# A two-layer graph network with expert layers: the node stage of layer 0, the experts' results and the table of layer 1 written anew

## The chip, the cores and the metric

The kernel runs as one launch on one core of a Trainium2 chip. The metric is device time in microseconds. The engines are TensorE (PE), VectorE (DVE), ScalarE (ACT), GpSimd (POOL) and SyncE (SP), which issues most of the DMA transfers.

## The reference

6250 nodes carry 256 values each, and 106250 edges (loops included) are sorted by their target. Four steps follow, each added to x:

```python
x = x + gnn0(layernorm(x), dist, src, dst)   # 4 heads of 64
x = x + ffn0(layernorm(x))                   # 8 experts, the 2 best of each token
x = x + gnn1(layernorm(x), src, dst)         # 8 heads of 32, elu
x = x + ffn1(layernorm(x))                   # 8 experts, 2 chosen once for all tokens
```

A graph step projects the rows, takes a softmax over the edges of each target and sums the weighted source rows: out = sum(e * row) / sum(e). ffn0 normalises its input again, with its own gamma and beta, forms logits, takes the two best of eight experts for each token with a softmax of the two, and adds w1 * y1 + w2 * y2, where an expert is gelu(x W1 + b1) W2 + b2 with 256, 512 and 256 values. All is float32.

## The kernel before

The program is a row of stages; at the end of each, `stage` clears its semaphores and all engines meet at a barrier. In order of time: `begin` (table of layer 0, in groups of four blocks of 128 rows), `edges` of layer 0, `nodes` of layer 0 (L1247), `route` (L1661), `experts` (L1774), `reload` (L516), `table` of layer 1 (L589), `edges` of layer 1, `nodes` of layer 1, and `ffn1`.

`nodes` takes the edge sums from `k.acc`, which holds them transposed: 256 features on partitions in two halves, nodes along the row, with the four heads' denominators in a third part. It works in ten batches of five blocks of 125 nodes (TB = 125, BATCH = 5, ROWS = 625). Per batch VectorE inverts 4 x 625 denominators (L1506); TensorE spreads each over its head's features (L1417); VectorE multiplies (L1486); TensorE transposes to rows (L1424); VectorE adds x (L1492). For layer 0 two layer norms follow, each with statistics (L547), aggregation (L555), a root on ScalarE and a normalisation (L569). The rows are transposed back (L1448), scaled on ScalarE (L1372), and multiplied with the router (L1454). VectorE picks the two best experts; TensorE counts, by matmuls with a triangle and with ones (L1461 and L1463), how many earlier tokens chose each; and VectorE makes the place of each token in its expert's region (L1626 to L1647). POOL then writes the normalised row to both places of the array `xs`, by one indirect DMA for each of the ten columns of 125 places (L1392), and waits until all have landed before it takes the next batch:

```python
pool.wait_ge(S("rows"), i * 2 + (1 + u))
nc.gpsimd.indirect_dma_start(
    k.xs, bass.IndirectOffsetOnAxis(ap=rows[:, u, b, j:j + 1].bitcast(U32), axis=0),
    y[:, u, b, :], None).then_inc(S("sent"), 16)
pool.wait_ge(S("sent"), (i * 2 + (1 + u)) * SENT)
```

The list of steps in `turn` of VectorE (functions `other` and `route`) sets the order: steps of the next batch's messages and of the previous batch's routing stand between those of this batch's norms.

`route` turns the counts into tiles of 256 rows of one expert, at most NT = 56, writes zeros behind each region's end, clears `k.acc` on POOL, and computes `slots`, the row of `ys` at which each token will find each of its two results (the operations at L1767 to the end of the function). `experts` handles the 56 tiles in loops of two: SP loads 256 rows of `xs`; TensorE transposes them; VectorE scales and splits them in a high and a low part (L1949 to L1956); POOL forms the low part of the first weights (L1859) and copies a bias (L1855); TensorE multiplies up (L1881), ScalarE applies gelu (L1923), TensorE multiplies down (L1891); VectorE evicts with the bias (L1962); SP stores the tile to `ys`, in the order of experts.

`reload` reads six lists for the edges. `table` of layer 1 takes ten batches of 625 rows: SP loads x (L626), POOL gathers both results of each token from `ys` by 100 indirect DMAs (L737), VectorE adds them with the shares of the softmax (L671) and normalises, TensorE transposes and projects (L714), SP stores the sum, the table rows and three bf16 parts of the targets' scores, `edst` (L635), the last in rows of 48 bytes.

## Time and profile before

| what | value |
|---|---|
| median of three runs | 3887.84 us (3886.29 to 3889.30) |
| profiled execution | 3886.04 us, span 3884.3 us |
| PE, DVE, ACT, POOL busy over the span | 81%, 69%, 59%, 56% |
| begin; edges of layer 0 | 0 to 112.5; to 1223.3 us |
| nodes of layer 0 | 1223.3 to 1516.9 us |
| route | to 1546.7 us |
| experts | to 1936.3 us |
| reload and table 1 | to 2211.8 us |
| edges of layer 1; nodes of layer 1; ffn1 | to 3350; to 3546; to 3884 us |

The ends of stages are read from the timeline, at the barriers. The shares over the whole span say little here, as each stage has another limit; the tables by stage are the thing to read. In a row of windows, PEclk is the granted clock of TensorE: 1.00 is the higher of its levels (2.4 GHz) and 0.50 the lower (1.2 GHz). The engine name SPq stands for SP's issue of a transfer; its time is how long SP was held by it.

### The profile page before, as it was taken

How to read it: one execution, taken by the hardware profiler on the slowest of the kernel's cores; microseconds unless marked ns; L12 is line 12 of the kernel's file. 1: busy time of each engine (PE TensorE's matmuls, PEld its weight loads, DVE VectorE, ACT ScalarE, POOL GpSimd, SP SyncE). 2: the span in 40 equal slices, each digit the busy share in tenths (PEclk: the TensorE clock that was granted, in tenths of full speed). 3: DMA queues.
4: the chain of work that ended last, by engine and by line, in shares of the span. 5: the costliest groups of instructions: out<-in, count | busy, mean ns of one | idle time of the engine just before them, and what ended most of it. 6: DMA issues, size and time to landing. Idle time of an engine off the chain costs nothing. (4 is left out here: it accounts for less than half of the span.)

```text
span 3884.3 us, 84992 instructions
## 1 busy us (share of the span) xinstructions
PE 3161.9 (81%) x23048; PEld 2387.6 (61%) x23049; DVE 2695.9 (69%) x8344; ACT 2300.7 (59%) x8770; POOL 2163.1 (56%) x2184
## 2 busy tenths in 40 slices
PE   6499999999997781999833279999899899763998
PEld 5366666666665661999822156666666666542998
DVE  5477877887787774444333268888888888885777
ACT  3376766776664121444311168988888888532775
POOL 3677777777771345333265377777777777022000
PEclk9698989998988555999956679999999999755999
DMA  7655555555553332222245455555555554132222
GB/s 169 140 139 135 135 139 137 134 137 138 138 126 117 114 103 71 80 78 78 81 116 139 119 146 144 143 144 136 143 142 139 143 138 128 45 105 85 59 66 67
DMA packets 550602, 459.72 MB, mean 118 GB/s; under 512 B 329673, under 2 KB 474203, under 8 KB 550225
## 3 DMA queue, kind: packets, MB, share of 16 engines
q0 software_dynamic: 105536, 249.16, 23.7%
q1 hardware_dynamic: 444689, 206.25, 21.0%
q8 instruction: 149, 2.44, 0.3%
q14 instruction: 228, 1.87, 0.2%
HBM read 378.65 MB, written 76.21 MB: 117 GB/s over the span
## 5 line engine op out<-in xcount | busy, mean ns | idle before, releaser
L853 POOL DMA_INDIRECT e1g<-rows,srcE x832 | 838.8, 1008 | 262.5 <-issue 249.4
L1120 DVE TENSOR_TENSOR acc<-acc,ps 128x384 f32 x1664 | 901.6, 542 | 119.2 <-PE ps L1145 81.4
L853 POOL DMA_INDIRECT e0g<-rows,srcE x832 | 815.5, 980 | 261.2 <-issue 249.1
L1132 ACT ACTIVATE e1msg<-e1g,e1wt 128x32 f32<-128x32 f32 x4160 | 904.1, 306 | 55.4 <-PE ps L1145 50.5
L1132 ACT ACTIVATE e0msg<-e0g,e0wd 128x64 f32<-128x64 f32 x2704 | 687.8, 334 | 81.3 <-PE ps L1145 69.6
L1144 PE MATMUL ps<-e1onehot,e1msg 128*128 128x128 f32 x3328 | 594.1, 303 | 70.6 <-DVE e1msg L1094 35.5
L1144 PE MATMUL ps<-e0onehot,e0msg 128*128 128x128 f32 x3328 | 627.2, 314 | 7.5 <-DVE acc L1120 1.3
L1144 PEld LDWEIGHTS ps<-e1onehot,e1msg 128*128 128x128 f32 x3328 | 453.8, 198 | 178.1 <-DVE acc L1120 103.4
L1144 PEld LDWEIGHTS ps<-e0onehot,e0msg 128*128 128x128 f32 x3328 | 467.1, 203 | 117.2 <-issue 62.2
L1145 PE MATMUL ps<-e0onehot,e0wt 128*4 128x128 f32 x1664 | 335.8, 285 | 0.0
L1145 PE MATMUL ps<-e1onehot,e1wt 128*8 128x128 f32 x1664 | 334.0, 284 | 0.0
L1091 DVE TENSOR_SCALAR e1onehot<-iota_b,e1relc 128x128 f32<-128x128 bf16 x832 | 251.8, 303 | 0.0
L1091 DVE TENSOR_SCALAR e0onehot<-iota_b,e0relc 128x128 f32<-128x128 bf16 x832 | 251.2, 302 | 0.0
L1392 POOL DMA_INDIRECT xs<-n0y,n0rows x100 | 118.1, 1181 | 168.4 <-issue 103.6
L1891 PE MATMUL ps<-f0w,ex_hT 128*128 x896 | 202.3, 379 | 0.0
L1923 ACT ACTIVATE ex_hT<-ps,ex_b1s 128x256 f32<-128x256 f32 x224 | 94.1, 471 | 151.0 <-PE ps L1881 150.9
L1891 PEld LDWEIGHTS ps<-f0w,ex_hT 128*128 128x128 f32 x896 | 166.1, 190 | 20.3
L1881 PE MATMUL ps<-ex_xp,ex_w1p 128*128 128x256 f32 x1344 | 172.3, 284 | 2.4 <-DVE ex_xp L1956 2.4
L1962 DVE TENSOR_TENSOR ex_out<-ps,ex_b 128x512 f32<-128x512 f32 x56 | 38.7, 692 | 188.4 <-PE ps L1891 188.4
L1881 PEld LDWEIGHTS ps<-ex_xp,ex_w1p 128*128 128x128 f32 x1344 | 162.3, 190 | 2.9 <-DVE ex_xp L1956 2.8
L1859 POOL TENSOR_TENSOR ex_w1p<-f0w,ex_w1p 128x1024 fp32r<-128x1024 f32 x56 | 132.7, 2370 | 40.4 <-ACT ex_w1p L1915 40.4
L706 PE MATMUL ps<-ident,tab1xn 125*128 125x125 f32 x100 | 26.2, 380 | 157.9 <-DVE tab1xn L569 157.9
(346 smaller groups left out, 5224.6 us busy)
## 6 DMA issues: line engine op xcount, KB each, us to landing
e0relrow<-rel_rows SPq DMA_DIRECT2D x52, 512.0 KB
e1relrow<-rel_rows SPq DMA_DIRECT2D x52, 512.0 KB
ex_xs<-xs SPq DMA_DIRECT2D x56, 256.0 KB
ys<-ex_out SPq DMA_DIRECT2D x56, 256.0 KB
e0g<-rows,srcE POOLq DMA_INDIRECT x832
e0edw<-edst SPq DMA_DIRECT2D x832, 3.0 KB
e1g<-rows,srcE POOLq DMA_INDIRECT x832
e1edw<-edst SPq DMA_DIRECT2D x832, 6.0 KB
```

What stands on the lines that cost most here:

```text
L853: nc.gpsimd.indirect_dma_start(g[:, u, j, :], None, k.rows, bass.IndirectOffsetOnAxis(ap=row, axis=0),).then_inc(S(f"gathered{u}"), 16)
L1091: nc.vector.tensor_scalar(onehot[:, j % NSLOT, :], k.iota_b[:, :], relc[:, u, j:j + 1], None, ALU.is_equal).then_inc(S("onehot"), 1)
L1120: nc.vector.tensor_tensor(window, window, aggr[j % NSLOT], ALU.add).then_inc(S("added"), 1)
L1132: last = nc.scalar.activation(msg[:, j % NSLOT, h * DH:(h + 1) * DH], g[:, u, j, h * DH:(h + 1) * DH], ACT.Copy, scale=weight(u, j)[:, h, :])
L1144: nc.tensor.matmul(aggr[q][:, s, :], msg[:, q, s * P:(s + 1) * P], onehot[:, q, :], start=True, stop=True)
L1145: nc.tensor.matmul(aggr[q][0:H, KD, :], hj(wt[:, u, :])[:, :, j], onehot[:, q, :], start=True, stop=True).then_inc(S("summed"), 1)
L1392: nc.gpsimd.indirect_dma_start(k.xs, bass.IndirectOffsetOnAxis(ap=rows[:, u, b, j:j + 1].bitcast(U32), axis=0), y[:, u, b, :], None).then_ ...
L1859: nc.gpsimd.tensor_tensor(w1p[:, q, 1, :, :], mine, w1p[:, q, 0, :, :], ALU.subtract).then_inc(S("w1p"), 1)
L1881: last = nc.tensor.matmul(psH[q][c], w1p[:, q, v, h, c * P:(c + 1) * P], xp[:, q, w, h, :], start=(h == 0 and m == 0), stop=(h == KD - 1 a ...
L1891: last = nc.tensor.matmul(psY[q][:, s, :], hT[:, q, c, s * P:(s + 1) * P], k.w2[:, bass.ds(e, 1), c, :].rearrange("p o n -> p (o n)"), sta ...
L1923: last = nc.scalar.activation(hT[:, q, c, :], psH[q][c], ACT.Gelu, bias=b1s[:, q, c:c + 1])
L1962: nc.vector.tensor_tensor(out[:, q, :, :], psY[q], b2[:, bass.ds(e, 1), :].to_broadcast([P, SUB, D]), ALU.add).then_inc(S("evicted"), 1)
```

## The change

Nodes of layer 0 have a function of their own, `nodes0`; `nodes` still serves layer 1. It takes twelve groups of four blocks of 128 rows and a tail of 106. TensorE transposes a block's sums and its denominators to rows; VectorE inverts 128 x 4 denominators and, for each head, divides and adds x in one operation. One norm stands for two: its root is taken of (1 + eps) var + eps^2. ScalarE makes a second copy of the normalised rows, and each copy gets one more value, its destination: 1 + token for the first choice, 1 + N + token for the second. So rows of `xs` have 257 values. Places that no token takes are filled by `route` with rows whose destination lies behind all tokens. POOL's scatters go on without a wait for landing, up to three groups deep.

In `experts` each tile's destinations are copied out by VectorE, and POOL stores the result by two indirect DMAs of 128 rows to `yab`, where the first result of token n stands in row 1 + n and the second in row 1 + N + n. The loops are written out. `route` no longer computes `slots`. `table1` replaces `reload` and `table` for layer 1: blocks of 128 rows, four groups in flight, three plain loads a group (x and both parts of `yab`) in place of the gathers; the six lists of `reload` are loaded behind the first four groups.

Rows of the instruction order show the change at two places. First TensorE in the node stage of layer 0, from the middle of a batch to its logits; `acc` holds the sums, `n0onT` the divided ones, `n0y` the normalised rows, `n0wr` the router. Before:

```order
L1417 MATMUL ps<-n0rden,n0spread 128x125 x2
L1424 MATMUL ps<-ident,n0onT 125x128 x4
L1417 MATMUL ps<-n0rden,n0spread 128x125 x4
L1424 MATMUL ps<-ident,n0onT 125x128 x2
...
L1448 MATMUL ps<-ident,n0y 128x125 x10
L1454 MATMUL ps<-n0wr,n0yt 125x8 x10
```

and now, one group:

```order
L1345 MATMUL ps<-ident,acc 128x128 x2
L1346 MATMUL ps<-ident,acc 128x4
L1355 MATMUL ps<-ident,n0y 128x128 x8
L1365 MATMUL ps<-n0wr,n0yt 128x8 x8
L1345 MATMUL ps<-ident,acc 128x128 x2
L1346 MATMUL ps<-ident,acc 128x4
L1371 MATMUL ps<-n0both,n0before 128x40
L1374 MATMUL ps<-n0both,n0ones 128x32
L1374 MATMUL ps<-n0both,n0ones 128x24
L1374 MATMUL ps<-n0both,n0ones 128x16
L1374 MATMUL ps<-n0both,n0ones 128x8
```

The spreads are gone. Three blocks of the next group are turned in ahead of this group's rows, the fourth behind its logits, and the count of the group before comes last. The second place is POOL in the experts stage (`ex_w1p` the split weights, `ex_out` the evicted tile). Before, two tiles:

```order
L1855 ISA
L1855 COPY ex_b1s<-ex_b 128x4
L1859 ISA
L1859 TENSOR_TENSOR ex_w1p<-f0w,ex_w1p 128x1024
L1853 REGISTER_ALU
L1855 ISA
L1855 COPY ex_b1s<-ex_b 128x4
L1859 ISA
L1859 TENSOR_TENSOR ex_w1p<-f0w,ex_w1p 128x1024
```

and now:

```order
L2197 ISA
L2197 COPY ex_b1s<-ex_b 128x4
L2201 ISA
L2201 TENSOR_TENSOR ex_w1p<-f0w,ex_w1p 128x1024
L2185 DMA yab<-ex_out,ex_dest 12757x256 x2
L2197 ISA
L2197 COPY ex_b1s<-ex_b 128x4
L2201 ISA
L2201 TENSOR_TENSOR ex_w1p<-f0w,ex_w1p 128x1024
```

The two scatters of tile t - 2 stand between the weights of tile t and those of tile t + 1.

The diff, cut to its core. The buffers and what is called:

```diff
-        k.xs = k.dram("xs", [E * REGION, D])
-        k.ys = k.dram("ys", [NT * ROWS_OF_TILE, D])
+        k.xs = k.dram("xs", [E * REGION, D + 1])
+        k.yab = k.dram("yab", [1 + 2 * N + ROWS_OF_TILE, D])
...
-                k.run = k.sb("run", [TB, 1, E])
-                k.iota8 = k.sb("iota8", [TB, E])
-                k.zero = k.sb("zero", [P, 1, D])
-                k.stage(nodes, 0, a["x"], k.x1)
...
+                k.iota8 = k.sb("iota8", [P, E])
+                k.blank = k.sb("blank", [P, SUB, D + 1])
+                k.stage(nodes0)
...
-            k.stage(reload)
-            k.stage(table, 1, k.x1, a["L1_gnn_W"], a["att1"])
+            k.stage(table1)
```

`nodes0`, new:

```diff
+def nodes0(k):
...
+                for g in range(NGRP):
+                    keep(g)
+                    if g + X0RING < NGRP:
+                        sp.wait_ge(S("y"), first_block[g + 1])
+                        sp.wait_ge(S(f"kept{g % X0RING}"), 16 * (g // X0RING + 1))
+                        load(g + X0RING)
...
+                    for h in range(KD):
+                        nc.tensor.transpose(psX[m % 3][0:n, h * P:(h + 1) * P], k.acc[:, h, row:row + n], k.ident[:, :])
+                    nc.tensor.transpose(psX[m % 3][0:n, D:D + H], k.acc[0:H, KD, row:row + n], k.ident[0:H, 0:H]).then_inc(S("turned_in"), 1)
...
+                for g in range(NGRP):
+                    ahead = range(len(sizes[g + 1])) if g + 1 < NGRP else []
+                    for b in ahead[:3]:
+                        turn_in(g + 1, b)
+                    for b in range(len(sizes[g])):
+                        turn_back(g, b)
+                    logit(g)
+                    for b in ahead[3:]:
+                        turn_in(g + 1, b)
+                    if g:
+                        count(g - 1)
+                count(NGRP - 1)
...
+                    act.wait_ge(S("var"), g + 1)
+                    nc.scalar.activation(mv[0:n, u, 0:nb, 1:2], mv[0:n, u, 0:nb, 1:2], ACT.Sqrt, bias=eps2[0:n, :], scale=1.0 + EPS).then_inc(S("root"), 1)
...
+                            nc.scalar.copy(y[0:n, uy, 0:nb, :, D], dest[0:n, first_block[g]:first_block[g] + nb, :]).then_inc(S("dest"), 1)
+                        nc.scalar.copy(y[0:n, uy, b, 1, 0:D], y[0:n, uy, b, 0, 0:D]).then_inc(S("y_again"), 1)
+                        act.wait_ge(S("yt_ps"), m + 1)
...
+                for g in range(NGRP):
+                    uy = g % Y0RING
+                    pool.wait_ge(S("rows"), g + 1)
+                    pool.wait_ge(S("y_again"), first_block[g + 1])
+                    pool.wait_ge(S("dest"), g + 1)
...
+                                k.xs, bass.IndirectOffsetOnAxis(ap=rows[0:n, uy, b, j:j + 1].bitcast(U32), axis=0),
+                                y[0:n, uy, b, j, :], None).then_inc(S(f"sent{uy}"), 16)
+                for g in range(NGRP - Y0RING, NGRP):
+                    pool.wait_ge(S(f"sent{g % Y0RING}"), sent_upto(g))
...
+                    for h in range(H):
+                        mine = xb[0:n, u, b, h * DH:(h + 1) * DH]
+                        last = nc.vector.scalar_tensor_tensor(mine, psX[m % 3][0:n, h * DH:(h + 1) * DH], rd[0:n, m % 4, h:h + 1], mine, ALU.mult, ALU.add)
...
+                    if g >= Y0RING:
+                        dve.wait_ge(S(f"sent{uy}"), sent_upto(g - Y0RING))
+                    dve.sem_inc(S("pause"), 1)
+                    for b in range(nb):
+                        nc.vector.tensor_scalar(y[0:n, uy, b, 0, 0:D], xb[0:n, u, b, :], mv[0:n, u, b, 0:1], mv[0:n, u, b, 1:2],
+                                                ALU.subtract, ALU.mult).then_inc(S("y"), 1)
+
...
+                for g in range(NGRP):
+                    normalise(g)
+                    routing = route_steps(g - 1) if g else []
+                    ahead = node_steps(g + 1) if g + 1 < NGRP else []
+                    for steps in ahead:
+                        for step in steps:
+                            step()
+                        for step in routing[:1]:
+                            step()
+                        del routing[:1]
+                    if ahead:
+                        aggregate(g + 1)
+                    for step in routing:
+                        step()
```

`route` and `experts`:

```diff
-                             k.zero[:, :, :].to_broadcast([P, ROWS_OF_TILE // P, D])).then_inc(S("zeros"), 16)
-            sp.wait_ge(S("zeros"), 16 * E)
+                             k.blank[:, :, :]).then_inc(S("blanks"), 16)
...
-            every = k.iota8[:, :].rearrange("p (z e) -> p z e", z=1).to_broadcast([TB, NB, E])
...
-                link(nc.vector.tensor_tensor(hit[:, :, :], hit[:, :, :], shift[:, :, :].to_broadcast([TB, NB, E]), ALU.mult))
...
-            link(nc.vector.tensor_copy(k.slots[:, :, :], moved[:, :, :]))
...
-                sp.wait_ge(S("evicted"), t + 3)
-                sp.dma_start(tile_rows(k.ys, t), out[:, q, :, :]).then_inc(S(f"stored{q}"), 16)
...
+                if t >= 2:
+                    sp.wait_ge(S("turned"), t - 1)
+                    sp.wait_ge(S("dest"), t - 1)
+                sp.dma_start(xs[:, t % 2, :, :], k.xs[bass.ds(at[t % 4], ROWS_OF_TILE), :].rearrange("(s p) d -> p s d", p=P)).then_inc(S(f"xs{t % 2}"), 16)
...
+            def spread(t):
+                pool.wait_ge(S("evicted"), t + 1)
+                if t:
+                    pool.wait_ge(S(f"stored{(t - 1) % 2}"), 16 * SUB * ((t - 1) // 2 + 1))
+                pool.sem_inc(S("pause"), 1)
+                for s in range(SUB):
+                    nc.gpsimd.indirect_dma_start(
+                        k.yab, bass.IndirectOffsetOnAxis(ap=dest[:, t % 4, s:s + 1].bitcast(U32), axis=0),
+                        out[:, t % 2, s, :], None).then_inc(S(f"stored{t % 2}"), 16)
...
-            with pool.Fori(0, NT // 2) as i:
-                which = expert_of(ENGINE.Pool, i * 2, 2)
-                for q in range(2):
-                    t = i * 2 + q
...
+            for t in range(NT):
+                q = t % 2
...
+                if t >= 2:
+                    pool.wait_ge(S("gelu"), t - 1)
...
+                mine = k.w1[:, bass.ds(which[t % 4], 1), :, :].rearrange("p o h n -> p (o h) n")
+                nc.gpsimd.tensor_tensor(w1p[:, q, 1, :, :], mine, w1p[:, q, 0, :, :], ALU.subtract).then_inc(S("w1p"), 1)
+                if t >= 2:
+                    spread(t - 2)
+            for t in range(NT - 2, NT):
+                spread(t)
+            for q in range(2):
+                pool.wait_ge(S(f"stored{q}"), 16 * SUB * (NT // 2))
 
...
+                    dve.wait_ge(S(f"stored{q}"), 16 * SUB * (t // 2 - 1))
                 dve.sem_inc(S("pause"), 1)
+                nc.vector.tensor_copy(dest[:, t % 4, :], xs[:, q, :, D]).then_inc(S("dest"), 1)
...
+                dve.wait_ge(S("down"), t + 1)
+                if t >= 2:
+                    dve.wait_ge(S(f"stored{q}"), 16 * SUB * (t // 2))
```

`table1` in place of `reload` and `table`:

```diff
+def table1(k):
+
+    nc, a, H = k.nc, k.a, HEADS[1]
...
+                def load(g):
+                    u = g % XRING
+                    sp.dma_start(tile_of_group(xb[:, u], g), rows_of_group(k.x1, g)).then_inc(S(f"x{u}"), 16)
+                    for j in range(2):
+                        sp.dma_start(tile_of_group(ya[:, j, u], g), rows_of_group(k.yab, g, 1 + j * N)).then_inc(S(f"x{u}"), 16)
...
+                def keep(g):
+                    sp.wait_ge(S("sum"), g + 1)
...
+                for g in range(NGRP):
+                    keep(g)
+                    if g:
+                        store(g - 1)
+                    if g + XRING < NGRP:
+                        sp.wait_ge(S("normed"), first_block[g + 1])
+                        sp.wait_ge(S(f"kept{g % XRING}"), 16 * (g // XRING + 1))
+                        load(g + XRING)
...
+                    for j in range(2):
+                        for b, n in enumerate(sizes[g]):
+                            last = nc.vector.scalar_tensor_tensor(xb[0:n, u, b, :], ya[0:n, j, u, b, :], k.share[0:n, first_block[g] + b, j:j + 1],
+                                                                  xb[0:n, u, b, :], ALU.mult, ALU.add)
+                        last.then_inc(S("half" if j == 0 else "sum"), 1)
+                        dve.wait_ge(S("half" if j == 0 else "sum"), g + 1)
+                        dve.sem_inc(S("pause"), 1)
...
+                sums(0)
+                stats(0)
...
+                rows(0)
...
+                for g in range(2, NGRP + 1):
+                    if g < NGRP:
+                        sums(g)
+                        stats(g)
+                    rows(g - 1)
+                dve.wait_ge(S("again"), 16 * len(loads))
...
+                for m in range(1, len(block_of)):
+                    turn(m)
+                    project(m - 1)
...
-                    for b in range(BATCH):
-                        for j in range(2):
-                            nc.gpsimd.indirect_dma_start(
-                                g[:, u, b, j, :], None, k.ys,
-                                bass.IndirectOffsetOnAxis(ap=idx[:, u, b, j:j + 1].bitcast(U32), axis=0)).then_inc(S(f"g{u}"), 16)
...
+                for g in range(NGRP):
```

## Rows read from the trace of the kernel before

**Rows 1.** Windows of four stages: us, busy us (count) of five engines, PEclk, DMA share, GB/s.
```profile
1223.30:1516.90 293.60, 192.03 (x720) 152.88 (x720) 180.51 (x734) 47.55 (x132) 118.44 (x102) 0.50 0.39 117
1516.90:1546.70 29.80, 0.00 (x0) 0.00 (x0) 27.72 (x36) 1.52 (x2) 16.03 (x1) 0.50 0.21 70
1546.70:1936.30 389.60, 377.71 (x2464) 351.21 (x2464) 157.20 (x280) 181.07 (x307) 143.55 (x112) 0.98 0.26 78
1936.30:2211.80 275.50, 93.14 (x312) 65.66 (x312) 87.22 (x267) 47.12 (x115) 137.27 (x171) 0.62 0.45 124
```

**Rows 2.** Tile n0x: ns min/median/max, first and last start in us.
```profile
L547 DVE BATCH_NORM_STATS2 n0st<-n0x x50: 404/409/428, 1244.4 to 1455.7; 125x6 f32<-125x256 f32 x50
```

**Rows 3.** Timeline, table 1: start us, us, engine, line, operation [idle before <-releaser].
```profile
1997.80 2.18 PE L714 MATMUL ps<-tab1wext,tab1xt 128*125 128x272 f32 x4
...
2043.31 4.37 DVE L671 SCALAR_TENSOR_TENSOR tab1x<-tab1g,tab1share,tab1x 125x256 f32<-125x256 f32 x10 [14.06 <-DMA tab1x<-x]
...
2049.50 6.40 SPq L626 DMA_DIRECT2D tab1x<-x  x1
...
2203.21 0.26 SPq L635 DMA_DIRECT2D edst<-tab1parts  x1
```

**Rows 4.** Timeline, nodes of layer 0: TensorE, ScalarE and VectorE.
```profile
1242.45 1.43 PE L1424 MATMUL ps<-ident,n0onT 128*125 128x128 f32 x4
...
1265.90 4.37 PE L1454 MATMUL ps<-n0wr,n0yt 128*125 128x8 f32 x20 [0.89 <-ACT n0yt L1372]
...
1288.54 3.98 ACT L1372 ACTIVATE n0yt<-ps,n0beta,n0gamma 128x125 f32<-128x125 f32 x10 [3.59 <-PE ps L1448]
...
1490.71 0.20 DVE L1626 TENSOR_TENSOR n0slot<-ps,run 125x40 f32<-125x40 f32 x1 [2.78 <-PE ps L1463]
...
1491.99 0.17 DVE L1647 CAST n0rows<-n0slotf 125x10 int32<-125x10 f32 x1 [0.17 <-DVE n0slotf L1640]
```

**Rows 5.** Line L1392, the scatters: ns min/median/max, first and last start; landing.
```profile
L1392 POOL DMA_INDIRECT xs<-n0y,n0rows x100: 1172/1180/1223, 1290.8 to 1510.1; - x100
...
DMA to landing us min/median/max: 3.5/3.8/5.1
```

**Rows 6.** Timeline, route: the first of the removed operations.
```profile
1541.59 0.57 DVE L1767 TENSOR_TENSOR rt_hit<-iota,chosen 125x400 f32<-125x400 f32 x1
```

**Rows 7.** Timeline, experts: one tile on TensorE, POOL and VectorE.
```profile
1711.26 3.62 PE L1891 MATMUL ps<-f0w,ex_hT 128*128 x16
...
1712.54 0.19 POOL L1855 COPY ex_b1s<-ex_b 128x4 f32 x1 [3.38 <-ACT ex_hT L1923]
...
1713.49 2.37 POOL L1859 TENSOR_TENSOR ex_w1p<-f0w,ex_w1p 128x1024 fp32r<-128x1024 f32 x1 [0.76 <-ACT ex_w1p L1915]
...
1715.07 3.06 PE L1881 MATMUL ps<-ex_xp,ex_w1p 128*128 128x256 f32 x24
...
1715.22 0.69 DVE L1962 TENSOR_TENSOR ex_out<-ps,ex_b 128x512 f32<-128x512 f32 x1 [3.09 <-PE ps L1891]
```

**Rows 8.** Timeline, nodes of layer 0: POOL's scatters and VectorE beside them.
```profile
1407.22 0.17 DVE L1647 CAST n0rows<-n0slotf 125x10 int32<-125x10 f32 x1
...
1408.31 1.18 POOL L1392 DMA_INDIRECT xs<-n0y,n0rows  x1 [9.32 <-DVE n0rows L1647]
...
1418.71 1.18 POOL L1392 DMA_INDIRECT xs<-n0y,n0rows  x1 [0.30 <-issue]
...
1418.90 2.04 DVE L569 TENSOR_SCALAR n0y<-n0x,n0mv 125x256 f32<-125x256 f32 x5
```

**Rows 9.** Line L853, edge stage of layer 0: POOL's gathers of 128 rows.
```profile
L853 POOL DMA_INDIRECT e0g<-rows,srcE x832: 950/957/1644, 113.0 to 1180.7; - x167
```

**Rows 10.** Timeline, begin (the table of layer 0): one block's projections.
```profile
92.74 1.06 PE L439 MATMUL ps<-b_wext,b_xt 128*128 128x264 f32 x4
```

**Rows 11.** Windows of begin.
```profile
28.00:32.00 4.00, 3.69 (x21) 2.95 (x20) 3.50 (x12) 2.27 (x8) 1.88 (x4) 1.00 0.79 247
60.00:80.00 20.00, 15.21 (x73) 12.20 (x72) 8.80 (x35) 7.93 (x25) 3.23 (x15) 0.91 0.63 163
```

## Prediction of the time

> **What bounds the kernel now.** I read the windows of the four stages that change first [rows 1]; between stages every engine meets at a barrier, so each stage has its own limit and its time is added to the others'. The reader should see four different stages. In nodes of layer 0 (293.6 us) no engine is busy for more than two thirds, and TensorE is granted 0.50, the lower of its two levels (1.2 GHz): a chain of short steps bounds it. Route (29.8 us) is VectorE's, 27.7 busy. Experts (389.6 us) is TensorE's, 377.7 busy at 0.98. Reload and table 1 (275.5 us) have no busy engine and half-idle DMA (0.45): something waits. Then I looked up, stage by stage, what one round costs.
>
> In nodes the first and last statistics of x stand at 1244.4 and 1455.7 [rows 2]. Nine rounds lie between them, less the 1.3 us that the last batch's five statistics spread over, so a round of 625 rows takes 23.3 us. In table 1 VectorE waits 14.06 us for x before its ten additions of 4.37 us [rows 3], and SP is held 6.40 us by one load of 125 partitions there. SP issues everything, so these holds stand in line.
>
> **Nodes of layer 0.** The new round is 512 rows. I follow its chain with the old prices [rows 4]: (a) VectorE's reciprocal, a hop, and the first of four normalisations, 0.7; (b) ScalarE, per block a copy and two scaled evictions. One eviction costs 3.98/10 = 0.40, so 12 are 4.8, and with the destination copy and TensorE's first transposes 5.5; (c) the logits, 16 records of 4.37/20 = 0.22, 3.5; (d) turn-in of the next group's fourth block, two transposes of 1.43/4 = 0.36, a 4-row one and a hop, 1.2; (e) VectorE's rest of that group (inversions, eight 64-wide divisions, statistics, three routing steps), about fifteen instructions of 0.2, 3.0; (f) the count, a wait of 2.78 for six matmuls, now five, 2.35; (g) from slot to published rows 1492.16 - 1490.71 = 1.45. The sum is 17.7, with ScalarE's tail 17.8. A chain with no slack in (e) gives 16.9; 0.3 more at each of nine hops gives 20.5. I take 17.8, since most terms are rows.
>
> The stage then runs: first normalisation some 12.5 after the start (1235.8; constants, four turn-ins and divisions), a round without routing 14.4, ten rounds of 17.8, one ahead of the 106-row tail 13.7. That reaches 1442. The last full group's rows come out 7.4 later, and POOL issues ten scatters, each 1.18 with 0.30 between them [rows 5]: 15 us, to 1465. The old stage ended 5.6 us after its last scatter (issued 1510.1, 1.2 long); some overlap of the head remains uncertain, so I take 1474. **Saved: 43 us**, with ends 14 (20.5 a round) and 53 (16.9). POOL's eight scatters, 11.9 a round, lie under the 17.8, and it no longer stops for their landing; the second copy on ScalarE is in (b).
>
> **Route.** The removed operations begin at 1541.59 [rows 6] and the stage ends at 1546.7, so at most 5 us goes; the barrier takes about 1. **Saved: 4** (0 to 5). POOL's 16 us clear is unchanged and ends earlier.
>
> **Experts.** A tile costs TensorE 3.06 up and 3.62 down [rows 7]: 6.69, covering everything else. Now POOL, not SP, stores: two scatters behind each subtraction. I count POOL's circle from the end of a tile's down: the eviction starts 0.34 later and lasts 0.69, 1.03 in all; a lead of 0.92 to see it (rows written by 1407.39, the first scatter 1408.31 [rows 8]); scatters 1.18 + 0.30 + 1.18 = 2.66; the bias copy 0.24; the subtraction of the next weights 2.37. That is 7.2, and then the next up may begin, which TensorE would start after 6.69. The delay of 0.5 falls on alternate tiles, since a late up also makes the next eviction late: 0.25 a tile, 56 tiles, **14 us lost**. By the gathers of 128 rows, 0.957 each [rows 9], the scatters are 0.45 shorter, the circle fits, and the cost is nothing, or 3 gained from the plain stores and loop branches that go. The upper end is 7.6 a tile, 51 us: 0.9 over 6.69 on every tile. I take 14, from the nearer scatter rows. The landing of a tile's scatters (3.5 to 5.1 us [rows 5]) is waited for only before the next tile's, and 1.0 + 1.5 + 3.8 = 6.3 stays under 6.69. VectorE's extra small copy, 0.2, lies beside TensorE.
>
> The trace speaks to one thing that could spoil this: scatters beside VectorE. A scatter took 1.18 while VectorE normalised from SBUF to SBUF [rows 8], and all 100 lie within 1172 to 1223 ns [rows 5]. The Trainium skill (SBUF — State Buffer, "SBUF: two separate sides") says the opposite: descriptors of a POOL-issued DMA cannot be written while VectorE runs such an operation. By that rule the sum would be that of the fourth rival below; the trace does not bear it out.
>
> **Reload and table 1.** A hundred gathers go, and 39 plain loads come (12 groups of three, three for the tail), with the reload's six behind the first four groups. A group moves three loads of 512 KB, a store of 512 KB, rows of 540 KB and 24 KB of edst: 2.63 MB. Work per group on VectorE: additions 4.37 x 0.8 = 3.5, statistics 1.6, aggregation, reciprocal and normalisation 2.2, together 7.3. TensorE: a block's two projections took 1.06 at the higher level [rows 10] and 2.18 at the lower [rows 3]; with its transposes 1.4 or 2.8, so 5.6 or 11.2 a group. DMA: 128-partition transfers moved 247 GB/s at a share of 0.79 [rows 11], or 313 when full; 163 at 0.63, or 259, is the low end. 2.63 MB takes 8.4 us (10.2), and the gap from the store of x2 to the load that waits for it adds about 1.1: 9.5 a group. DMA is last. Four groups' loads are in flight from the start and end near 36 us; seven waits of 9.5 reach 103 for group 11; its addition, projection and stores, and the tail group, reach 125; the old stage ended 8.6 after its last store was issued [rows 3]: 133. **Saved: 142** (275.5 - 133), with ends 155 (no gap) and 110 (the low rate with late starts, and some TensorE). SP, which had been held 5 to 6 us a transfer, must be held about 0.5; that is the largest assumption here.
>
> One page weighs on this term: the Trainium skill (DMA: Bandwidth & Descriptors, "Specifications") puts the limit at about 358 GB/s per core. An estimate by it is 7.3 us a group and some 12 us less in all; the row's 313 decides.
>
> **The sum.** 43 + 4 - 14 + 142 = 175 saved. The profiled execution took 3886.0 (span 3884.3); its difference to the median of the three runs, 3887.8, is smaller than their spread. 3886.0 - 175 = **3711**. All ends together are 3669 and 3809, which would need every end at once.
>
> **The rivals.**
> 1. POOL paces the experts at 7.6. For: POOL is the only engine whose circle is above 6.69. Against: evictions beside a subtraction were not stretched (1715.22, 0.69 long, beside 1713.49 to 1715.86 [rows 7]). 37 more: 3748. Chance 0.13.
> 2. TensorE paces table 1 at 1.2 GHz: 12.2 groups of 11.2 with head and tail 171 us. For: the stage had 0.62 before. Against: layer 0's table, at 128 rows, ran mostly at the higher level [rows 11]. 38 more: 3749. Chance 0.14.
> 3. The nodes' chain takes 20.5 a round: 29 more, 3740. Chance 0.09.
> 4. Scatters are held while VectorE casts and subtracts from SBUF to SBUF (about 1.3 us a tile): the circle is 8.5, (8.5 - 6.94) x 56 = 87 more, 3798. Chance 0.03.
> 5. Slower than before: the landing wait sets the experts' tile. Each spread waits for the one before to land; with lead and issue of 2.4 and a landing L, a tile takes 2.4 + L. Eating the other 189 us needs 189/56 = 3.4 over 6.69, 10.1 a tile, so L above 7.7. Longest seen 5.1 [rows 5]. At L = 8.2 the tile is 10.6 and the time 3886.0 - 189 + 219 = 3916. Chance 0.02.
> That the loads are no plain ones, or the norm not single, is not a rival: the program's order shows both.
>
> **How the numbers follow.** The forecast has the remaining 0.59. Its own spread is 3690 to 3735 (nodes -10 to +15, experts -14 to +10, table -13 to +15, taken together in part). Rivals 1 to 3 end at 3740 to 3749, two of them together at up to 3786. The range 3665 to 3770 holds these one at a time; left out are rivals 4 and 5 and pairs. A difference of 0.2%, 8 us, is the least that can be told from no change; all but rival 5 and some unforeseen stall are faster by far more: faster 0.97, same 0.01, slower 0.02.
>
> **What would show it.** Right: nodes' rounds 17 to 18.5 us apart; route about 26; expert tiles 6.7 to 7.0 apart with TensorE's short waits ending on POOL; table 1 within 120 to 150 us, SP's loads held about 0.5 us, VectorE waiting for x. Wrong: POOL waiting for landings in experts; TensorE without gaps at 0.5 in table 1; loads of 6 us on SP; nodes' rounds above 20.

## Result and the profile after

The changed kernel takes 3719.32 us (median of four runs, 3712.39 to 3723.25), the kernel before 3887.07 in the runs beside it: a ratio of 0.9569, 95% interval 0.9551 to 0.9587. The forecast was 3711, with a range of 3665 to 3770. The profiled execution after took 3712.4 us with a span of 3710.6. Its windows of the four stages, with the columns of [rows 1]:

```profile
1217.70:1461.10 243.40, 138.54 (x565) 106.67 (x565) 115.60 (x734) 60.58 (x187) 96.88 (x98) 0.50 0.42 141
1461.10:1491.20 30.10, 0.00 (x0) 0.00 (x0) 23.55 (x27) 1.53 (x2) 16.04 (x1) 0.50 0.31 70
1491.20:1895.30 404.10, 378.45 (x2464) 351.46 (x2464) 161.19 (x336) 147.70 (x281) 258.88 (x224) 0.96 0.25 77
1895.30:2040.00 144.70, 75.93 (x306) 58.03 (x306) 84.72 (x267) 37.60 (x112) 18.11 (x67) 0.76 0.80 238
```

| stage | before | predicted | after | change |
|---|---|---|---|---|
| nodes of layer 0 | 293.6 | 251 | 243.4 | -50.2 |
| route | 29.8 | 26 | 30.1 | +0.3 |
| experts | 389.6 | 404 | 404.1 | +14.5 |
| reload and table 1 | 275.5 | 133 | 143.4 | -132.1 |

(The last window reaches 1.3 us into the next stage. Where kernels are compared below, the table is measured to the first transfer of the edges: 144.4 for the change.) The four sum to -167.5; the span fell by 173.7. The other 6 lie in stages whose work is the same; the end of begin alone stands anywhere from 104.5 to 112.3 us in the profiles of this study.

**Nodes.** One full round of the chain, from one first normalisation to the next, in the timeline:

```profile
1309.18 1.38 DVE L1494 TENSOR_SCALAR n0y<-n0x,n0mv 128x256 f32<-128x256 f32 x4 [0.18 <-DVE n0mv L1488]
1309.62 0.21 ACT L1409 COPY n0y<-n0dest 128x8 f32<-128x8 f32 x1 [3.59 <-DVE n0y L1494]
...
1314.58 3.56 PE L1365 MATMUL ps<-n0wr,n0yt 128*128 128x8 f32 x16 [1.39 <-ACT n0yt L1415]
...
1318.88 0.18 DVE L1447 RECIPROCAL n0rd<-ps 128x4 f32<-128x4 f32 x1 [5.19 <-PE ps L1346]
...
1322.04 0.65 PE L1371 MATMUL ps<-n0both,n0before 128*128 128x40 f32 x2 [3.20 <-DVE n0both L1536]
...
1324.38 0.19 DVE L1541 TENSOR_TENSOR n0slot<-ps,run 128x32 f32<-128x32 f32 x1 [1.96 <-PE ps L1374]
...
1325.91 0.74 DVE L1494 TENSOR_SCALAR n0y<-n0x,n0mv 128x256 f32<-128x256 f32 x2 [0.18 <-DVE n0mv L1488]
```

It is the predicted chain, engine by engine, and 16.73 us long: each bracket names the engine that the prediction put there. The scatters behind it (line L1436, as [rows 5]: ns min/median/max, first and last start), and GpSimd's own sequencer at the end of the stage (POOLq; GpSimd is POOL in the rows, and SyncE is SP):

```profile
L1436 POOL DMA_INDIRECT xs<-n0y,n0rows x98: 970/974/1568, 1259.7 to 1444.9; - x98
...
DMA to landing us min/median/max: 2.5/2.9/7.0
```

```profile
L1297 POOLq COMPARE_BRANCH  x1: 37/37/37, 1452.0 to 1452.0; - x1
L1297 POOLq DRAIN  x1: 8056/8056/8056, 1452.2 to 1452.2; - x1
```

A scatter of 128 rows takes 0.97 us, not the 1.18 of 125 rows [rows 5]. But after the last one has landed and GpSimd has left its program (1452.0), a drain of its queue (the row DRAIN) lasts 8.06 us, and every engine waits for it at the barrier. The stage ends 14.6 us after the last scatter's issue (1444.9 + 1.57 to 1461.1), where before it was 5.6 and the drain 1.9 (1514.1 to 1516.0). (The 1.2 that two expectations below name beside it is the drain of layer 1's nodes, which scatter nothing.)

**Route.** The timeline of its start, and the branches with which VectorE and SyncE leave the stage's program:

```profile
1461.14 16.04 POOL L2077 MEMSET acc<- 128x19134 f32 x1 [14.65 <-POOLq L116]
1461.18 16.02 DVE L2094 CAST rt_end<-run 1x8 int32<-1x8 f32 x1 [28.97 <-PEq L116]
...
1478.12 5.03 SPq L2070 DMA_DIRECT2D xs<-blank  x8
...
1485.31 0.21 DVE L2127 TENSOR_TENSOR share<-share,rt_e 128x49 f32<-128x49 f32 x1
```

```profile
L2061 DVEq COMPARE_BRANCH  x1: 67/67/67, 1485.6 to 1485.6; - x1
...
L2061 SPq COMPARE_BRANCH  x1: 33/33/33, 1490.4 to 1490.4; - x1
```

The same two in the kernel before:

```profile
L1696 SPq COMPARE_BRANCH  x1: 38/38/38, 1541.4 to 1541.4; - x1
...
L1696 DVEq COMPARE_BRANCH  x1: 51/51/51, 1545.8 to 1545.8; - x1
```

VectorE is done 4 us earlier relative to the stage, as predicted; SyncE, which waits for its padding rows to land, now comes last. Issue to end took 12.3 us (1478.12 to 1490.4); before, the same eight writes took 7.5 (1533.88 to 1541.4), with rows of 1024 bytes instead of 1028. And the first cast, of eight numbers, lasts as long as GpSimd's clearing beside it: 16 of the 23.55 busy us in the window are VectorE being held (e5 tests this).

**Experts.** The stage is 14.5 longer, as predicted, but not where it was predicted: from the first to the last eviction (1513.3 to 1878.9) it takes 365.6 us, against 364.6 before; the first eviction comes 0.9 later into the stage. What grew is the tail, from the last eviction to the next stage: 16.4 instead of 3.8. The evictions after and before, and the last part of the tail:

```profile
L2313 DVE TENSOR_TENSOR ex_out<-ps,ex_b x56: 691/692/693, 1513.3 to 1878.9; 128x512 f32<-128x512 f32 x56
```

```profile
L1962 DVE TENSOR_TENSOR ex_out<-ps,ex_b x56: 690/692/693, 1567.9 to 1932.5; 128x512 f32<-128x512 f32 x56
```

```profile
L2159 DVEq DRAIN  x1: 703/703/703, 1878.9 to 1878.9; - x1
...
L2159 POOLq DRAIN  x1: 9206/9206/9206, 1885.3 to 1885.3; - x1
```

**Table 1.** VectorE's additions and SyncE's transfers for one group in steady state:

```profile
1944.84 3.49 DVE L659 SCALAR_TENSOR_TENSOR t_x<-t_ya,share,t_x 128x256 f32<-128x256 f32 x8 [3.97 <-DMA t_ya<-yab]
...
1947.63 1.52 SPq L627 DMA_DIRECT2D x<-t_x  x1
...
1955.19 3.49 DVE L659 SCALAR_TENSOR_TENSOR t_x<-t_ya,share,t_x 128x256 f32<-128x256 f32 x8 [3.16 <-DMA t_ya<-yab]
...
1956.39 0.36 SPq L614 DMA_DIRECT2D t_x<-x  x1
```

```profile
1944.80:2006.90 62.10, 36.02 (x133) 27.39 (x134) 39.46 (x126) 17.28 (x53) 7.50 (x30) 0.81 0.92 260
```

This load of x holds SyncE 0.36 us instead of 6.40 [rows 3] (medians of the stage: 0.36 for x, 0.51 for the results, the longest 2.7), VectorE waits 2.7 to 4.0 us a group for data instead of 14, and the DMA share is 0.92: transfers bound the stage, six groups in 62.1 us.

### The profile page after: what moved, and what is told of

Read it like the earlier page. It is cut to its first block and busy times, and to the rows that moved or that the text cites. A ratio compares the mean times of both kernels' runs of the same rounds, so it can differ in the third digit from the quotient of the medians.

```text
span 3710.6 us, 83127 instructions
## 1 busy us (share of the span) xinstructions
PE 3084.3 (83%) x22887; PEld 2328.5 (63%) x22887; DVE 2624.0 (71%) x8388; ACT 2270.1 (61%) x8796; POOL 2125.7 (57%) x2187
## 5 line engine op out<-in xcount | busy, mean ns | idle before, releaser
L1436 POOL DMA_INDIRECT xs<-n0y,n0rows x98 | 96.9, 989 | 177.7 <-ACT n0y L1409 87.8
L2185 POOL DMA_INDIRECT yab<-ex_out,ex_dest x112 | 117.6, 1050 | 121.0 <-DVE ex_out L2313 101.7
L1159 PEld LDWEIGHTS ps<-e1onehot,e1wt 128*8 128x8 f32 x1664 | 89.8, 96 | 103.9 <-issue 7.8
```

Of the source, the lines that this page charges most:

```text
L1159: nc.tensor.matmul(aggr[q][0:H, KD, :], hj(wt[:, u, :])[:, :, j], onehot[:, q, :], start=True, stop=True).then_inc(S("summed"), 1)
L1436: nc.gpsimd.indirect_dma_start(k.xs, bass.IndirectOffsetOnAxis(ap=rows[0:n, uy, b, j:j + 1].bitcast(U32), axis=0), y[0:n, uy, b, j, :], No ...
L2185: nc.gpsimd.indirect_dma_start(k.yab, bass.IndirectOffsetOnAxis(ap=dest[:, t % 4, s:s + 1].bitcast(U32), axis=0), out[:, t % 2, s, :], Non ...
```

## The experiments

Four questions stayed: what GpSimd's drain is and what sets it; what ends the route stage; whether scatters pace the experts; and what in table 1 gave the 132 us. Stage times are read from each profile.

**e1: the node stage's scatters as a loop.** GpSimd's scatters stand in the changed kernel as straight-line code; before they were a loop.

```diff
-                for g in range(NGRP):
+                with pool.Fori(0, 4) as i:
+                    for uy in range(Y0RING):
```

> The changed kernel's node stage of layer 0 ends 14.6 us after its last scatter was issued off (1446.5 to 1461.1), where the kernel before took 5.6. Its POOL drain at the stage's end lasts 8.06 us; before, 1.2 to 1.9. Here the scatters of the twelve full groups stand in a loop of four turns again, as before, and only the tail's are written out. Theory A (the drain belongs to indirect transfers of 128 rows, 0.97 us each, in place of 125 rows, 1.18 us each, however they are written): the drain stays at 7 to 9 us and the time is that of the changed kernel within 3 us. Theory B (the drain belongs to long straight-line code on POOL): the drain falls below 2.5 us, the node stage is 6 to 8 us shorter.

```profile
L1297 POOLq DRAIN  x1: 8063/8063/8063, 1451.4 to 1451.4; - x1
```

The drain is 8.06 us again and the nodes take 243.2. A loop instead of straight-line code does not change its length: theory B falls.

**e2: the landing waits moved to SyncE.** GpSimd no longer waits for its last scatters at the end of the nodes and of the experts; SyncE does.

```diff
-                for g in range(NGRP - Y0RING, NGRP):
-                    pool.wait_ge(S(f"sent{g % Y0RING}"), sent_upto(g))
...
+                for g in range(NGRP - Y0RING, NGRP):
+                    sp.wait_ge(S(f"sent{g % Y0RING}"), sent_upto(g))
```

> POOL's last waits for landing, in the node stage of layer 0 and in the experts, are made by SP, so that POOL goes to its drain right after its last scatter. Theory A1 (the drain ends a fixed time after the last indirect transfer, whatever POOL waited for in between): the drains grow to about 13.5 us (nodes) and 10.8 (experts), and both stages keep their lengths of 243.4 and 404.1 us within 1. Theory A2 (the drain takes 8 to 9 us from where it begins): the drains stay at 8.1 and 9.2 and the stages are 5.5 and 1.5 us shorter.

```profile
L1297 POOLq DRAIN  x1: 21826/21826/21826, 1434.8 to 1434.8; - x1
```

This drain begins while scatters are still being issued and ends at 1456.6, some 9.4 us after the last one's issue; in the experts it ends 9.2 after. Nodes fall by 4.4 us to 239.0, experts by 1.4 to 402.7; the one run took 3705.9. Neither theory came out whole: the drains grew, as A1 said (to 21.8 and 11.2), and the stages are shorter, nearly as A2 said. So the landing can lie beside the drain, but the 9 us remain.

The kernel before had such a drain too, in the edge stage of layer 0, behind its gathers of 128 rows:

```profile
L842 POOLq DRAIN  x2: 24641/24845/25049, 1166.5 to 3288.7; - x2
```

The first ends at 1191.1, 9.2 us after the issue of the last gather (1180.7 [rows 9], 1.2 long). It cost nothing there, since that stage lasts to 1223.3, but it was a row by which the end of the nodes could have been priced.

**e12: 125 rows a scatter.**

```diff
-  k.yab, bass.IndirectOffsetOnAxis(ap=dest[:, t % 4, s:s + 1].bitcast(U32), axis=0),
-  out[:, t % 2, s, :], None)
+  k.yab, bass.IndirectOffsetOnAxis(ap=dest[0:TB, t % 4, s:s + 1].bitcast(U32), axis=0),
+  out[0:TB, t % 2, s, :], None)
```

> In the experts each scatter sends 125 of its 128 rows (three results of each 128 are left out; so that their places hold zeros, the route stage first writes zeros over the whole table of results, which lengthens that stage by some 35 to 60 us). It asks why GpSimd's queue drain at the end of the experts and of layer 0's nodes takes 8.1 to 9.2 us where, after the scatters of 125 rows of before, it took 1.2 to 1.9. Theory P (the drain's length goes with scatters that fill all 128 partitions): the drain at the end of the experts falls from 9.2 to 1 to 3 us and the tail after the last eviction from 16.4 to some 9. The rival (it is the same for 125 rows; something else in the stages set it): 8 to 9.5 us again.

The scatters, the drain at the end of the experts, and one tile in the timeline:

```profile
L2187 POOL DMA_INDIRECT yab<-ex_out,ex_dest x112: 1172/1182/1316, 1537.9 to 1918.0; - x112
...
DMA to landing us min/median/max: 3.6/3.7/4.0
```

```profile
L2161 POOLq DRAIN  x1: 2993/2993/2993, 1921.8 to 1921.8; - x1
```

```profile
1692.54 2.38 POOL L2203 TENSOR_TENSOR ex_w1p<-f0w,ex_w1p 128x1024 fp32r<-128x1024 f32 x1
...
1694.74 0.69 DVE L2315 TENSOR_TENSOR ex_out<-ps,ex_b 128x512 f32<-128x512 f32 x1 [3.62 <-PE ps L2241]
1695.06 3.04 PE L2229 MATMUL ps<-ex_xp,ex_w1p 128*128 128x256 f32 x24 [0.15 <-POOL ex_w1p L2203]
...
1701.82 0.69 DVE L2315 TENSOR_TENSOR ex_out<-ps,ex_b 128x512 f32<-128x512 f32 x1 [3.97 <-PE ps L2241]
...
1708.52 0.69 DVE L2315 TENSOR_TENSOR ex_out<-ps,ex_b 128x512 f32<-128x512 f32 x1 [3.62 <-PE ps L2241]
```

Theory P holds for the drain: it is 3.0 us instead of 9.2. The issue is 1.18 again, the landing 3.7 instead of 2.7, and GpSimd's queue moves about 128 packets a scatter (13403 in 105 between 1540 and 1900) where it was 48 (4989 in 104 between 1500 and 1860). The tail after the last eviction falls by 2.7 only, from 16.4 to 13.7, and not to some 9: issue and landing of the last scatters are longer. A scatter of 128 rows is cheaper to issue and to land and dearer to end with.

The run gave something more. The evictions now take 375.9 us from first to last, 10.3 more than after the change, and the timeline shows the prediction's mechanism to the letter: TensorE's next up waits for GpSimd's subtraction, on alternate tiles, which stand 7.08 and 6.70 apart. At 1.18 us a scatter, GpSimd's circle is the longest. In the changed kernel it just fits: the scatters of a tile take 1.01 and some 1.1 there, and in a tile of its timeline the subtraction ends at 1667.19, TensorE's down at 1667.21. From its first to its last eviction TensorE waited for the subtraction once, for 0.5 us.

**e7: no scatter in the experts.**

```diff
-                if t >= 2:
-                    spread(t - 2)
...
+            def store(t):
+                sp.wait_ge(S("evicted"), t + 1)
+                sp.dma_start(there[at_row:at_row + ROWS_OF_TILE, :].rearrange("(s p) d -> p s d", p=P), out[:, t % 2, :, :])
```

> In the experts GpSimd issues no scatter; SyncE stores each tile's 256 results as plain rows in the order of the tiles, so they don't stand where layer 1's table reads them (the placement of the results is left out, the work of every other stage is the same). Theory E (the scatters cost the experts nothing within the tiles, TensorE's 6.69 us a tile being the pace with them and without, and only the tail after the last tile): the evictions keep their spacing, 365.6 us from first to last +- 1.5, and the stage falls by some 12 us from 404.1 to 391 to 394. The prediction's own step (GpSimd's round of 7.2 us against TensorE's 6.69 set the tiles apart by 0.25 us each): the evictions come some 14 us closer together, 352 us, and the tail stays.

```profile
L2309 DVE TENSOR_TENSOR ex_out<-ps,ex_b x56: 691/692/693, 1513.7 to 1878.3; 128x512 f32<-128x512 f32 x56
```

Evictions over 364.6 us, 1.0 less than with the scatters; the stage 391.3, so 12.8 less. Theory E holds: all but 1 us of the scatters' cost lies behind the last tile.

**e3: rows of 272 words.** The experts' input rows become 1088 bytes instead of 1028.

```diff
-        k.xs = k.dram("xs", [E * REGION, D + 1])
+XW = 272
...
+        k.xs = k.dram("xs", [E * REGION, XW])
```

> The rows of xs are 272 values long (1088 bytes, a multiple of 64) in place of 257 (1028 bytes); the 15 further values are zeros and are written and read with the rest. Theory C (route saved nothing because its pad writes of 1028-byte rows ran at 160 to 225 GB/s where those of 1024 ran at 340): the pads' writes return to some 340 GB/s, SP is done 3 to 5 us earlier, route takes 25 to 27 us in place of 30.1, and the experts and nodes stay within 3 us. Rival (the longer row itself or the source's layout slows them): route stays at 30 or grows by the 6% of bytes.

The route stage took 25.6 us, 4.5 less than in the profile of the change; in the seven profiles that have this stage as the change has it, it was 28.4 to 30.1, so 2.8 to 4.5 less. 3707.3 us (3703.5 to 3710.0), a ratio of 0.9551 [0.9535, 0.9567]. What the DMA moved in 40 slices, for the change between 1478 and 1491 and for e3 between 1480 and 1489 us:

```profile
GB/s 0 0 0 250 316 345 342 351 326 335 247 196 218 212 215 215 225 193 209 180 174 196 155 152 221 215 269 275 212 130 66 32 6 0 0 0 0 0 0 0
```

```profile
GB/s 0 0 0 0 0 0 169 368 324 377 339 368 387 339 358 382 343 324 392 377 315 382 387 324 339 377 363 319 377 387 373 353 368 334 63 0 0 0 0 0
```

More bytes in less time: the rate stays at 315 to 390 GB/s, where with rows of 1028 bytes it began at 316 to 351 and then fell to some 150 to 275. With rows of 1088 bytes SyncE leaves 0.4 us after VectorE (1488.4 and 1488.0), and the predicted 4 us of the route stage are there.

**e6: the nine operations back in the route stage.**

```diff
+            for j in range(2):
+                link(nc.vector.tensor_tensor(hit[:, :, :], every, k.best[:, :, j:j + 1].to_broadcast([P, NB, E]), ALU.is_equal))
+                link(nc.vector.tensor_tensor(hit[:, :, :], hit[:, :, :], every, ALU.mult))
+                link(nc.vector.tensor_reduce(moved[:, :, j], hit[:, :, :], AX.X, ALU.add))
...
```

> The nine operations that the change took out of the route stage are put back on VectorE, on other data and with results that nobody reads (added work, nothing of the output changes). Theory C (the padding rows' writes end the stage, at 29.3 us in, and VectorE's chain, which ends some 24 us in, has 5 us to spare): the stage stays within 1 us of 30.1. The rival (VectorE's chain bounds the stage, as the prediction had it): +4 us, 34.

```profile
L2064 SPq COMPARE_BRANCH  x1: 33/33/33, 1482.1 to 1482.1; - x1
...
L2064 DVEq COMPARE_BRANCH  x1: 67/67/67, 1482.9 to 1482.9; - x1
```

29.5 us. VectorE ends 4.2 us later than without them (28.6 into the stage instead of 24.4) and the stage is no longer than the 28.4 to 30.1 of the other profiles. Here VectorE leaves last, 0.8 us after SyncE, whose writes took 10.8 us in this profile and 12.3 in that of the change. So beside such writes what the change removed there was worth at most about 1 us, not 4.

**e5: the clearing moved into the table.**

```diff
-            nc.gpsimd.memset(k.acc[:, :, :], 0.0).then_inc(S("cleared"), 1)
...
+                    if g < 12:
+                        third, piece = divmod(g, 4)
+                        nc.gpsimd.memset(k.acc[:, third, lo:hi], 0.0).then_inc(S("cleared"), 1)
```

> The clearing of the 24-MB sum tiles leaves the route stage, where GpSimd does it first of all for 16.0 us, and is done in twelve pieces between the groups of layer 1's table. Theory C (the writes of the padding rows end the route stage: SyncE issues them 17 us into it, once the count of each expert is known, and they take 12.3 us) against its rival that VectorE's own chain of some 24 us still sets the end. If the count waits for the clearing through GpSimd, the writes start some 15 us earlier and the stage falls from 30.1 to some 25 us, where VectorE's chain ends it; under the rival that the count does not wait for it, the stage stays at 30.1 +- 0.5. Table: 144.7 of the change; the pieces are 16 us of GpSimd in a stage in which it is busy 18 of 145, so 0 to +5. Sum: 3705 to 3712 if C holds with VectorE next, 3712 to 3717 if not.

```profile
1452.42 0.16 DVE L2093 CAST rt_end<-run 1x8 int32<-1x8 f32 x1 [28.61 <-PEq L116]
...
1453.51 5.04 SPq L2075 DMA_DIRECT2D xs<-blank  x8
...
1460.90 0.21 DVE L2126 TENSOR_TENSOR share<-share,rt_e 128x49 f32<-128x49 f32 x1
```

12.5 us, and not 25: I had expected VectorE's chain to keep its 24 us. Without the clearing the cast takes 0.16 instead of 16.02, and the whole chain 8.7; SyncE's writes end the stage, at 1464.1, as theory C said. Of what read as VectorE's 27.7 busy us in [rows 1], 16 were GpSimd's. (The sum tiles, 128 x 19134 values, are 9.8 MB and not the 24 of the expectation.) The table took 146.0, 1.6 more. 3684.7 us, a ratio of 0.9509 [0.9491, 0.9527]; of the 23 us that this is below the change's ratio, the two stages account for 16 and the rest is the spread of the unchanged ones.

The Trainium skill (SBUF — State Buffer, "SBUF: two separate sides") says that GpSimd and VectorE, the latter in some kinds of its operations, share a pair of ports under an exclusive lock: whichever starts first has it for its whole instruction, and the other blocks. The trace fits: the cast was held 16.02 us beside the 16.04 of the clearing, and not without it.

**e4: the second copy on GpSimd.** In the nodes, ScalarE copies each normalised block a second time; here GpSimd does it.

```diff
-                        nc.scalar.copy(y[0:n, uy, b, 1, 0:D], y[0:n, uy, b, 0, 0:D]).then_inc(S("y_again"), 1)
...
+                        nc.gpsimd.tensor_copy(y[0:n, uy, b, 1, 0:D], y[0:n, uy, b, 0, 0:D]).then_inc(S("y_again"), 1)
```

> The second copy of the normalised rows in the node stage of layer 0, one of ScalarE's three operations for a block (0.40 us each), is made by POOL, which works some 10 of a round's 16.1 us. Theory D (ScalarE's evictions are a link of the round's chain): a round is 1.4 to 1.8 us shorter, the stage 17 to 22. Rival (VectorE or TensorE sets the round and ScalarE is covered): the stage stays within 3 us; or POOL's copies and VectorE's normalisations hold each other and the round grows by 1 to 2 us.

The round falls from 16.73 to 16.41 and the stage by 1.3 to 242.1; 3715.5 us, a ratio of 0.9575 [0.9559, 0.9591], which is the change's own within its interval. Theory D falls for the most part. ScalarE's part of the round, the prediction's term (b), falls from 4.96 to 4.30 and not by 1.6: ScalarE now waits for TensorE's transposes, up to 0.8 us at a time. VectorE's part, term (e), grows from 3.16 to 3.50 beside GpSimd's copies (its cast of eight values takes 0.34 instead of 0.15), and VectorE is busier over all (104.1 us instead of 97.4 between 1230 and 1410).

**e10: before's two stages with plain loads.**

```diff
+                    for j in range(2):
+                        sp.dma_start(g[:, u, :, j, :], rows_of(k.yab, row + (1 + j * N))).then_inc(S(f"x{u}"), 16)
...
-                            nc.gpsimd.indirect_dma_start(
-                                g[:, u, b, j, :], None, k.ys,
```

> The two stages of before (a first pass over the stream for the norm, then the table) with their batches of 625 rows on 125 partitions, but with the two results of a node loaded as plain rows by SyncE in place of GpSimd's indirect loads; the gate's shares are read from the wrong columns, so layer 1's numbers are wrong from here on, with the same work. Theory T (transfers of 125 partitions hold SyncE 5 to 6 us each, and two passes read the stream twice): the two stages together take 260 us or more. The rival (the plain loads are the gain, and the indirect ones were the cost): 180 us or less.

```profile
L878 SPq DMA_DIRECT2D tab1g<-yab x20: 1749/5606/6397, 1902.9 to 2171.4; - x20
```

```profile
1900.00:2210.00 310.00, 87.93 (x312) 62.13 (x312) 84.20 (x265) 47.12 (x115) 14.32 (x61) 0.61 0.33 104
```

The two stages take 326 us, 50 more than before (276.5 by the same measure), and the whole kernel 3895.3, a ratio of 1.0044 [1.0030, 1.0058] although nodes are 50 us faster. Plain rows alone, in the two passes of before, would have eaten the whole gain: a load of results holds SyncE 5.6 us in the median, and the DMA share is 0.33.

**e11: 125 partitions in the change's own loads.**

```diff
+                    n = (TB if g >= XRING else P) if groups[g][1] else groups[g][2]
-                    sp.dma_start(tile_of_group(xb[:, u], g), rows_of_group(k.x1, g)).then_inc(S(f"x{u}"), 16)
+                    sp.dma_start(tile_of_group(xb[:, u], g)[0:n], rows_of_group(k.x1, g)[0:n]).then_inc(S(f"x{u}"), 16)
```

> In layer 1's table the three loads of each group from the fifth to the twelfth fill 125 of the 128 partitions (three rows of each block of 128 are left out and their places keep rows of an earlier group; all else is unchanged). Theory T (transfers over 125 partitions are what held SyncE in the stages of before): each such issue holds SyncE 4 to 6 us where one over 128 takes 0.3 to 0.5 us when its queue has room, a group of five transfers goes from 9.4 to 14 to 20 us, and the stage from 144.4 to some 180 to 230 us. The rival (the number of partitions is not it; the second pass and the shallow ring of two batches were): the stage stays within 3 us of 144.4.

```profile
1940.00:2060.00 120.00, 46.72 (x165) 34.82 (x163) 44.45 (x142) 19.45 (x59) 7.54 (x31) 0.70 0.46 149
```

```profile
1967.80 5.32 SPq L617 DMA_DIRECT2D t_ya<-yab  x2
1973.16 4.42 SPq L628 DMA_DIRECT2D x<-t_x  x1
```

198.9 us: 54.5 more for eight groups, 6.8 a group, for moving 2% less, at a DMA share of 0.46 instead of 0.92. Theory T holds for the time. Not every issue is held 4 to 6 us, as it had it: the load of x takes 0.27 us in the median, those of the results 1.29 (the longest 4.8), and the stores of x2, still over 128 partitions but behind them in SyncE's order, 4.2 instead of 0.95. The transfers are slower (a load of x lands 11.5 us after its issue in the median instead of 7.6), and whichever issue comes next is held.

The Trainium skill (DMA: Bandwidth & Descriptors, "Why a DMA increments its semaphore by 16 and not by 1") says that a transfer runs on the largest number of engines, up to 16, that divides the slowest dimension of both sides: 16 for 128 partitions. An estimate by that rule is 5 for 125. The trace fits: a share of 0.33 is 5.3 of 16 engines in e10, where nearly all transfers are over 125 partitions, and 0.92 is 14.7 in the change's steady state.

**e9: gathers again, in the change's groups.**

```diff
-                    for j in range(2):
-                        sp.dma_start(tile_of_group(ya[:, j, u], g), rows_of_group(k.yab, g, 1 + j * N))
...
+                    for b, n in enumerate(sizes[g]):
+                        for j in range(2):
+                            nc.gpsimd.indirect_dma_start(
+                                ya[0:n, j, u, b, :], None, k.yab,
+                                bass.IndirectOffsetOnAxis(ap=idx[0:n, j, first_block[g] + b:first_block[g] + b + 1].bitcast(U32), axis=0))
```

> Layer 1's table keeps its groups of blocks of 128 rows, four in flight, but the two results of each node come by indirect transfers of GpSimd (eight a group, at an index that is the row's own number) in place of SyncE's plain loads; the same bytes arrive. Theory T (what the change gave came from whole transfers of 128 partitions and from dropping the second pass over the stream; the indirect form by itself costs only GpSimd's issue): a group takes 8 times 1.0 to 1.27 plus some 1.4 us of GpSimd's other work, 9.5 to 11.6 us, and the stage 145 to 180 us. The rival (the indirect loads were the cost that went): 250 us or more, near the 275 that reload and table took before.

171.7 us, 27 more than with plain loads, at 11.7 a group (1965.8 to 2035.8 for six), the 8 x 1.27 + 1.4 that was expected of GpSimd's issue. 3738.4 us, a ratio of 0.9644 [0.9628, 0.9660]. So of the 132 us some 27 came from replacing the gathers, given the rest; the larger part needed 128 partitions, one pass and more loads in flight.

**best: e2, e3 and e5 together.**

> Three edits of the experiments together on the changed kernel: rows of 272 words for the experts' inputs (e3), the sum tiles cleared in twelve pieces in layer 1's table (e5), and the wait for the last scatters' landing on SyncE (e2). Route: 12.5 us with the clearing away, of which SyncE's writes of padding at 1028 bytes a row take 11.4; at 7.5 they end with VectorE's chain of 8.7, so 9 to 10. Nodes 239, experts 402.7, table 146. Against e5 alone that is -3, -4 and -1.3: some 3676 us on the run's own clock of before at 3878, a ratio of 0.9485 (0.946 to 0.951). If the terms overlap, e5's 0.951.

```profile
1211.20:1450.60 239.40, 138.40 (x565) 106.57 (x565) 116.33 (x736) 60.56 (x187) 96.55 (x98) 0.50 0.44 146
1450.60:1460.40 9.80, 0.00 (x0) 0.00 (x0) 7.94 (x27) 1.53 (x2) 0.00 (x0) 0.50 0.66 227
```

3678.8 us (3674.9 to 3682.1, five runs), a ratio of 0.9490 [0.9477, 0.9503]: faster than both kernels. The route stage is 9.8 us instead of 30.1, VectorE 7.94 busy in it instead of 23.55; SyncE and VectorE leave it 0.2 us apart. Nodes 239.4, experts 402.9, the table 142.5. Against e5 alone the gain shows in the stages, while the intervals of the two ratios overlap.

## Why the prediction came out, point by point

- **Nodes: mechanism right, two sizes off.** Seven terms of the round, predicted and measured: (a) 0.7, 0.44; (b) 5.5, 4.96; (c) 3.5, 3.56; (d) 1.2, 0.74; (e) 3.0, 3.16; (f) 2.35, 2.34; (g) 1.45, 1.53; sum 17.8 against 16.73. Ten rounds make 11 us, an earlier first normalisation (11.3 us in, not 12.5) and ten scatters at 0.97 instead of 1.18 some 2 more: the last scatter's issue ended 228.8 us in, not 242. The end took back 5.6 of it: 14.6 us after the last scatter where 9 was allowed. The row of 5.6 came from scatters of 125 rows, whose drain is short. e1 leaves the drain's length as it is, and e12 moves it, in the experts, with the rows of a scatter.
- **Route: this step failed.** "At most 5 us goes", with 4 taken as saved, took VectorE's chain for the bound. It was, before, by 4 us; the row width that the change gave the padding made SyncE's writes 3 to 5 us longer at the same time (10.6 to 12.3 instead of 7.5), and they became the end (e3, e6). The stage came out at 30.1, or 28.4 to 30.1 over the profiles, and not at 26. The prediction had counted every instruction removed and had not asked what a row four bytes longer does to the writes. The reading of [rows 1], that route "is VectorE's", had a second fault that cost nothing here: 16 of its 27.7 busy us were GpSimd's clearing (e5).
- **Experts: the number right, the reason wrong.** 14 us were to come from GpSimd's circle, 0.25 a tile; the tiles kept their pace within 1 us (e7) and 12.6 us came from the tail: the issue and landing of the last scatters, and then the drain of 9.2. The step that failed is the choice between two bounds. The prediction had both: 1.18 from the scatters of 125 rows [rows 5], called the nearer, and 0.957 from the gathers of 128 rows [rows 9], at which "the circle fits, and the cost is nothing". (By its own terms the circle is then 7.22 - 0.45 = 6.77, still 0.08 over TensorE's 6.69.) The number of rows decided, not the direction. At 1.18 the mechanism does act, at 0.19 a tile (e12). The sign that it named, short waits of TensorE that end on POOL, came once in the changed kernel. That the tail made up the sum is chance.
- **Reload and table 1: mechanism right, size off by 10.** Predicted 142 saved, measured 132. DMA is last, SyncE is held 0.36 to 0.51 us a load in the median, and four groups are in flight. A group in steady state takes 10.35 us instead of 9.5: the rate at full share was 260/0.92 = 283 GB/s, between the two bounds taken from [rows 11], 313 and 259, and the prediction took the upper. The last full group's data stood at 111.6 us instead of 103, the end at 143.4 instead of 133. The estimate of 7.3 us a group by the Trainium skill's 358 GB/s (DMA: Bandwidth & Descriptors, "Specifications") was farther off.
- **The rivals.** TensorE at the lower level did not pace table 1: it was granted 0.81 in steady state and busy 36.0 of 62.1 us. The round of 20.5 and the circle of 7.6 did not come. Nor did the fourth: in the experts a scatter beside a whole cast of VectorE (0.43 us, SBUF to SBUF) took 1.01 us where it took 0.97 in the nodes, and the longest of the stage 1.25, so the 1.3 us a tile are not there. In the nodes the scatter beside VectorE's normalisation took 1.00 (1309.76, in the round). Of what the prediction cites from the Trainium skill (SBUF — State Buffer, "SBUF: two separate sides"), descriptors held up while VectorE works, the traces show at most these 0.03 to 0.28 us a scatter. The landing was 2.7 us in the experts, far below 7.7.
- **The sum.** -43 - 4 + 14 - 142 = -175 was forecast and the four stages gave -167.5: nodes 7 better, route 4 worse, table 10 worse. The unchanged stages added -6, and so the span fell by 173.7; the nearness to 175 is partly luck, as is that of the experts' 14.5 to 14. (The ends that the prediction states add up to 3670 and 3813, where it has 3669 and 3809; its range does not rest on them.)

What stays open: why a drain after scatters of all 128 partitions takes 8 to 9 us (the runs show what it goes with, not what is done in it), and how the part of table 1 that isn't the gathers divides among one pass instead of two, 128 partitions and the deeper ring. e11 prices the partitions of the loads alone, at 54.5 us for eight of the thirteen groups.

## What to carry to other kernels

Price an indirect transfer by rows of the same number of partitions, and add what GpSimd's queue needs after the last one before a barrier. Before replacing gathers by plain loads, look at how long one plain load of that shape holds SyncE: with 125 partitions, in the stages of before, the replacement lost 50 us (e10); with 128, in the new stage, it won 27 (e9). Where an engine's first small instruction of a stage lasts as long as a large one beside it on another engine, suspect that its busy time is a wait.

## What the runs showed of the hardware that was not expected

- GpSimd's drain at the end of a stage: 8.06 and 9.21 us after scatters of 128 rows, 2.99 after scatters of 125 rows (1.9 in the kernel before). Started early, it ends 9.2 to 9.4 us after the issue of the last scatter or gather of 128 rows.
- A scatter of 128 rows: 0.97 to 1.01 us of issue in the median and 48 packets; of 125 rows 1.18 us and 128 packets; the two of 106 rows up to 1.57 us.
- Writes of rows of 1028 bytes: some 150 to 275 GB/s for most of the time, of 1024 or 1088 bytes some 300 to 390.
- A cast of eight numbers on VectorE: 16.02 us beside GpSimd's clearing of 16.04, 0.16 without it.
